# The state scan of a two-block kernel goes by token halves, with the last states carried over

### What does this kernel compute?

```python
def _L1_attn_ref(x, W_in, conv_w, conv_b, A_log, D, W_x, W_dt, b_dt, W_out):
    xz = x @ W_in.T
    xr, z = jnp.split(xz, 2, axis=-1)
    ...                                   # causal convolution of 4 taps over the tokens
    xs = jax.nn.silu(xc.transpose(0, 2, 1))
    x_dbl = xs @ W_x.T
    dt_r, b_sel, c_sel = jnp.split(x_dbl, [DT_RANK, DT_RANK + D_STATE], axis=-1)
    dt = jax.nn.softplus(dt_r @ W_dt.T + b_dt)
    a_diag = -jnp.exp(A_log)
    def step(h, inp):
        dt_t, b_t, c_t, x_t = inp
        a_bar = jnp.exp(dt_t[:, :, None] * a_diag)
        h = a_bar * h + (dt_t * x_t)[:, :, None] * b_t[:, None, :]
        y = jnp.einsum('bds,bs->bd', h, c_t) + D * x_t
        return (h, y)
    ...
    return y * jax.nn.silu(z) @ W_out.T

h = _layernorm(x) * (1 + ca) + sa
x = x + ga * _L1_attn_ref(h, ...)
h = _layernorm(x) * (1 + cb) + sb
x = x + gb * _L1_ffn_ref(h, ...)          # (h @ W_exp + b) -> butterfly -> gelu -> butterfly -> @ W_con
```

### What does the change do?

Each state is scanned in two rounds, one for each half of the tokens: rounds 0 to 15 are the 16 states of half 0, rounds 16 to 31 those of half 1. A scan instruction now has 512 tokens; GpSimd copies the last column of each state of half 0 to a small tile, and the scan of half 1 takes it as its initial value. GpSimd makes u for two channel tiles in one instruction, which keeps its size. The scanned states have a ring of three rounds. The decay takes one PSUM bank in place of two. The ways of summing are divided anew: of the 128 pairs of round and token tile VectorE adds 36, GpSimd adds 24, and 68 go through ScalarE and TensorE into PSUM. The gates, W_out products, last norm and up products of half 0 are placed by round number inside the rounds of half 1; what ScalarE keeps of the up products waits for its Gelu until the scan is over. After the scan, half 1's gates and W_out products come first, then half 0's down products around half 1's norm, then half 1's up and down products. In the front part, half 1's products with D and its C columns take other places and banks.

```diff
-    HRING, URING, ABANKS, OUT_BANKS = 8, 4, (4, 6), (4, 5)
-    TURN_BANKS, SUM_BANKS = (0, 1), (2, 3)
-    ADDED, SUMMED, POOLED, BEHIND = (0, 2, 4, 6), (1, 5), (3, 7), DTL + 1
-
-    Z_BANKS, Z_PLACE, Z_STEP = ((2, 3), (0, 1)), 90, 4
+    ROUNDS, HROUNDS, UPAIRS, BRING, SCALED = NH * S, 3, 4, 3, 6
+    A_BANKS, TURN_BANKS, SUM_BANKS = (6, 7), (4, 5), ({1: 0, 2: 1, 3: 2}, {1: 3, 3: 2})
+    YT_BANKS, OUT_BANKS, DOWN0_BANKS = ((0, 0), (0, 1)), ((1, 1), (6, 7)), (4, 5)
+
+    def way(q, j):
+
+        h, state = divmod(q, S)
+        if j == 0:
+            return "added"
+        if h == 0:
+            return "pooled" if j == 3 and state % 2 else "summed"
+        if j == 3 and state >= S // 2 and state % 2:
+            return "added"
+        return "pooled" if j == 2 else "summed"
+
+    ORDER = [(q, j) for q in range(ROUNDS) for j in range(NT // NH)]
+    ADDED, SUMMED, POOLED = ([qj for qj in ORDER if way(*qj) == name] for name in ("added", "summed", "pooled"))
+    TO_SCALE = [qj for qj in ORDER if way(*qj) != "added"]
+    MIXED = ((0, 3), (1, 3))
+    TILE_ORDER = (3, 1, 2, 0, 4, 5, 6, 7)
+    AT_YG = (18.0, 18.4, 18.8, 19.8)
+    AT_YT, AT_OUT = (18.9, 19.7, 20.5, 21.3), (19.4, 20.2, 21.0, 21.8)
+    AT_LN, AT_UP, UP_STEP = 22.5, 24.9, 0.8
...
+        carry = sb("carry", [P, S, DTL])
...
-        h_r = [part(T * i, T) for i in range(HRING - 1)] + [cos[:, :]]
-        bb = [part(T * (HRING - 1 + i), T) for i in range(2)]
+        h_r = [part(first, DTL * HALF).rearrange("p (d t) -> p d t", d=DTL) for first in (4 * T, 6 * T, 0)]
+        bb = [part(8 * T, HALF), part(8 * T + HALF, HALF), cos[:, 0:HALF]]
...
-            for h in range(NH):
-                wait(b_out[h], 1)
-
-            for s in range(S):
-                if s == 1:
-                    for h in range(NH):
-                        wait(dt_ready[h], DTL)
-                if s >= 2:
-                    wait(u_ready, (s - 1) * DTL)
-                bb_in[s % 2].step(sp.dma_start(bb[(s + 1) % 2], b_d[s].partition_broadcast(P)))
+            wait(w_con_ready, FT // 2)
+            for q in range(ROUNDS):
+                h, s = divmod(q, S)
+                if s == 0:
+                    wait(b_out[h], 1)
+                if q >= BRING:
+                    wait(u_ready, 2 * (q - BRING) + 2)
+                bb_in[q % BRING].step(sp.dma_start(bb[q % BRING], b_d[s:s + 1, half_cols(h)].rearrange(
+                    "a t -> (a t)").partition_broadcast(P)))
...
+            def steps_of_scan():
+
+                yield AT_LN + 0.3
+                inverse_root(3, 0)
+                yield AT_UP + 0.5
+                bias_x(0)
...
+            def carry_states(q):
+
+                pool.wait_ge(h_ready.sem, h_ready.at((q + 1) * DTL))
+                carried.step(pool.tensor_copy(carry[:, q, :], h_r[q % HROUNDS][:, :, HALF - 1]))
...
+            parts = due([steps_of_scan()])
+            for q in range(ROUNDS):
+                h, s = divmod(q, S)
+                pool.wait_ge(bb_in[q % BRING].sem, bb_in[q % BRING].at(q // BRING + 1))
+                for p in range(2):
+                    u = 2 * q + p
+                    if s == 0:
+                        pool.wait_ge(dtx_ready[h].sem, dtx_ready[h].at(2 * p + 2))
+                    if u >= UPAIRS:
+                        pool.wait_ge(h_ready.sem, h_ready.at(2 * (u - UPAIRS) + 2))
+                    u_ready.step(pool.tensor_tensor(u_r[u % UPAIRS], dtx[:, 2 * p:2 * p + 2, half_cols(h)],
+                                                    bb[q % BRING].unsqueeze(1).broadcast_to([P, 2, HALF]), ALU.mult))
+                    if p == 0 and 0 <= q - 2 < S:
+                        carry_states(q - 2)
+                    if p == 0 and q >= 3:
+                        add_scaled(q - 3)
+                    advance(parts, q - 1 + p / 2)
+            for q in range(ROUNDS - 3, ROUNDS):
+                add_scaled(q)
+            advance(parts, DONE - 1)
+
+            inverse_root(3, 1)
+            bias_x(1)
...
+            def scale_states(q, j):
+
+                if (q, j) not in TO_SCALE:
+                    return
+                m, i = TO_SCALE.index((q, j)), q // S * TH + j
+                wait(c_ready[q // S], 1)
+                wait(h_T, q * TH + j + 1)
+                if m >= SCALED:
+                    before = TO_SCALE[m - SCALED]
+                    if before in SUMMED:
+                        wait(y_summed, SUMMED.index(before) + 1)
+                    else:
+                        wait(y_pooled, POOLED.index(before) + 1)
+                y_scaled.step(A(scaled_t[m % SCALED], whole(TURN_BANKS[j % 2]), ACT.Copy, scale=c_t[:, i, q % S:q % S + 1]))
...
+            def steps_of_scan():
+
+                for k in range(TH):
+                    yield AT_YT[k] + 0.25
+                    turned_gated(k)
+                for i in range(TH):
+                    yield AT_LN + 0.5 + 0.2 * i
+                    wait(ln_ready[3][0], 1)
+                    (ln_even, ln_odd)[i % 2][3][0].step(A(normal[3][i], X[:, i], ACT.Identity,
+                                                          bias=norm[:, 5, i:i + 1], scale=norm[:, 4, i:i + 1]))
+                yield AT_LN + 1.9
+                norm_turned(3, 0)
+                for f in range(FT):
+                    yield AT_UP + UP_STEP * f + 0.35
+                    wait(f_psum, f + 1)
+                    f_kept.step(A(gl[0][f], whole(f % 2), ACT.Identity, bias=gelu_b[:, f:f + 1]))
...
             act.wait_ge(ev("a_exp"), 2)
-            for s in range(S):
+            parts = due([steps_of_scan()])
+            for q in range(ROUNDS):
+                h, s = divmod(q, S)
                 for d in range(DTL):
-                    n = s * DTL + d
+                    n = q * DTL + d
                     if n >= 2:
-                        act.wait_ge(h_ready.sem, h_ready.at(n - 1))
+                        wait(h_ready, n - 1)
                     if s == 0:
-                        for h in range(NH):
-                            wait(dt_ready[h], d + 1)
-                            wait(d_read[h], TH)
-                    a_ready.step(A(a_psum[n % 2], dt_t[:, d], ACT.Exp, scale=a_neg[:, s:s + 1]))
-                    if s == 0:
+                        wait(dt_ready[h], d + 1)
+                    a_ready.step(A(whole(A_BANKS[n % 2]), dt_t[:, d, half_cols(h)], ACT.Exp, scale=a_neg[:, s:s + 1]))
...
+                    if d == 0 and q >= 2:
+                        scale_states(q - 2, 3)
+                    if d >= 2 and q:
+                        scale_states(q - 1, d - 1)
+                    advance(parts, (n - 1) / DTL)
...
+            for k in range(TH, NT + 2):
+                if k < NT:
+                    z_ready.step(A(z_tiles[k], z_tiles[k], ACT.Silu))
+                if k >= TH + 2:
+                    turned_gated(k - 2)
+            for f in range(FT):
+                wait(f_kept, f + 1)
+                f_ready.step(A(gl[0][f], gl[0][f], ACT.Gelu))
+            norm_odd(3, 1)
+            norm_turned(3, 1)
+            for f in range(FT):
+                wait(f_psum, FT + f + 1)
+                f_ready.step(A(gl[1][f], whole(f % 4), ACT.Gelu, bias=gelu_b[:, f:f + 1]))
...
+            def add_y(q, j):
+
+                n, i = ADDED.index((q, j)), q // S * TH + j
+                wait(h_T, q * TH + j + 1)
+                if n and (q - 1, j) in ADDED or (q - 2, j) in ADDED:
+                    wait(y_added, n)
+                y_added.step(V.scalar_tensor_tensor(out=y_s[:, i], in0=whole(TURN_BANKS[j % 2]),
+                                                    scalar=c_t[:, i, q % S:q % S + 1], in1=y_s[:, i],
                                                     op0=ALU.mult, op1=ALU.add))
...
+            def gates_of_half():
+                for k in range(TH):
+                    yield AT_YG[k]
+                    gate(k)
+
+            def outputs_of_half():
+                for k in range(TH):
+                    yield AT_OUT[k] + 0.4
+                    add_output(k, OUT_BANKS[0][k % 2])
+                yield AT_LN
+                aggregate(3, 0)
+
+            parts = due([gates_of_half(), outputs_of_half()])
...
+                    first = carry[:, s, d:d + 1] if h else 0.0
+                    h_ready.step(V.tensor_tensor_scan(h_r[q % HROUNDS][:, d], whole(A_BANKS[n % 2]),
+                                                      u_r[n // 2 % UPAIRS][:, d % 2], first, ALU.mult, ALU.add))
+                    if q and d == 0:
+                        add_y(q - 1, 0)
+                    if q and d == 2 and (q - 1, 3) in ADDED:
+                        add_y(q - 1, 3)
+                    advance(parts, q + (d + 1) / DTL)
+            advance(parts, DONE - 1)
+            for j in (0, 3):
+                add_y(ROUNDS - 1, j)
...
-                    wait(dt_ready[1], DTL)
+                    wait(d_read[1], i - TH + 3)
...
+            def sum_states(q, j):
+
```

(160 more changed lines are left out.)

323 lines of the change are left out of this document (120 added, 203 removed).

### What did one profiled run look like?

How to read it: one execution, slowest core, us unless ns; L and a number is a source line. 1 busy time by engine, 2 the same in 40 slices (tenths; PEclk the granted TensorE clock), 3 DMA queues, 4 the chain that set the end, 5 groups by cost and what they waited for, 6 DMA issues and landing times.

```text
span 610.5 us, 9330 instructions; the slowest of 8 cores (606.2 to 610.5 us)
## 1 busy us (share of the span) xinstructions
PE 513.6 (84%) x3736; PEld 336.1 (55%) x3736; DVE 415.0 (68%) x617; ACT 286.3 (47%) x363; POOL 306.8 (50%) x237
## 2 busy tenths in 40 slices
PE   2999898999899998989989587776777765899997
PEld 2857664555557775654434254544444444574486
DVE  3367397989796225367476899999999999352011
ACT  0323014344336767646552756556556555545300
POOL 1000414999994011111105799999999997114000
PEclk9999599999899999999995767777777779999999
DMA  8964777000000000000002121121121110000001
GB/s 213 263 226 115 219 204 196 30 4 1 4 1 4 2 2 3 1 1 1 3 2 69 34 70 35 39 66 34 35 69 35 34 35 1 0 1 0 0 28 42
DMA packets 19888, 32.44 MB, mean 53 GB/s; under 512 B 4259, under 2 KB 12963, under 8 KB 19843
## 3 DMA queue, kind: packets, MB, share of 16 engines
q1 hardware_dynamic: 18614, 30.73, 18.3%
q10 hardware_dynamic: 1232, 1.12, 0.6%
HBM read 24.25 MB, written 1.21 MB: 42 GB/s over the span
## 4 chain that ended last, share of the span: by engine, by line
PE 47%; POOL 19%; DVE 16%; issue 10%; ACT 3%; DMA 3%; SPq 2%; DVEq 0%; ACTq 0%; POOLq 0%
POOL arena L771 14%; PE PS L1613 6%; DVE slots L1201 6%; PE PS L1569 5%; PE PS L1870 5%; PE PS L1582 4%; PE PS L1860 4%; POOL arena L760 3%; PE PS L1476 3%; PE PS L1426 3%; DVE arena L1365 3%; PE PS L1845 2%; DMA arena<-in_WqT 2%; DVE arena L1353 2%; PE PS L1717 1%
## 5 line engine op out<-in xcount | busy, mean ns | idle before, releaser
L771 POOL TENSOR_TENSOR arena<-arena 128x1024 f32<-128x1024 f32 x64 | 149.7, 2363 | 35.5 <-DMA arena<-b_d 30.8
L1820 PE MATMUL PS<-ident,arena 128*128 128x128 f32 x448 | 88.5, 336 | 54.5 <-DVE arena L1353 47.0
L1365 DVE TENSOR_TENSOR_SCAN arena<-PS,arena 128x1024 f32<-128x1024 f32 x56 | 127.1, 2276 | 3.0 <-ACT PS L979 3.0
L1820 PEld LDWEIGHTS PS<-ident,arena 128*128 128x128 f32 x448 | 64.6, 170 | 96.9 <-DVE arena L1353 36.8
L952 ACT ACTIVATE arena<-PS 128x1024 f32<-128x1024 f32 x72 | 73.6, 1024 | 71.2 <-PE PS L1582 54.4
L1201 DVE TENSOR_REDUCE slots<-PS 128x1 f32<-128x512 f32 (+3 forms) x152 | 93.1, 658 | 18.8 <-PE PS L1572 17.1
L979 ACT ACTIVATE PS<-arena,a_neg 128x1024 f32<-128x1024 f32 x64 | 71.3, 1115 | 5.5 <-DVE arena L1365 4.8
L1569 PE MATMUL PS<-arena 96*128 96x512 bf16 (+3 forms) x192 | 59.1, 345 | 7.0 <-DMA arena<-arena 2.2
L1582 PE MATMUL PS<-arena 99*128 99x128 bf16 x576 | 55.9, 221 | 0.2 <-DMA arena<-n_pieces 0.2
L727 POOL TENSOR_SCALAR norm<-mv 128x4 f32<-128x4 f32 x6 | 1.4, 229 | 104.3 <-DVE mv L1253 104.3
L1613 PE MATMUL PS<-arena 128*32 128x128 f32 x1152 | 51.4, 282 | 0.0
(11 more groups left out here) (233 smaller groups left out, 926.6 us busy)
## 6 DMA issues: line engine op xcount, KB each, us to landing
arena<-b_d SPq DMA_DIRECT2D x16, 512.0 KB, 4.7
arena<-arena SPq DMA_DIRECT2D x22, 192.0 KB
arena<-arena SPq DMA_DIRECT2D x22, 64.0 KB
z_first<-in_x SPq DMA_DIRECT2D x2, 512.0 KB, 7.7
arena<-in_WqT SPq DMA_DIRECT2D x1, 1024.0 KB, 11.9
arena<-in_WkT SPq DMA_DIRECT2D x1, 1024.0 KB, 15.4
w_in<-in_WvT SPq DMA_DIRECT2D x1, 1024.0 KB, 15.8
X<-in_L_ffn_W_expT SPq DMA_DIRECT2D x1, 1024.0 KB, 10.9
```

Source lines behind the costliest of these rows:

```text
L771: u_ready.step(pool.tensor_tensor(u_r[n % URING], dtx[:, d], bb[(s + 1) % 2], ALU.mult))
L1365: h_ready.step(V.tensor_tensor_scan(h_r[n % HRING], a_psum[n % 2], u_r[n % URING], 0.0, ALU.mult, ALU.add))
L1820: last = tr(PS[:, TURN_BANKS[n % len(TURN_BANKS)], d * P:(d + 1) * P], h_r[(s * DTL + d) % HRING][:, i * P:(i + 1) * P], ident[:, :])
```

### What were the times without the change?

| | before |
|---|---|
| median of the runs | 614.3 us |
| the profiled execution, its time | 612.24 us |
| its span on the slowest core | 610.5 us (the other cores 606.2 to 609.5) |
| PE busy | 513.6 us, 84% |
| VectorE (DVE) busy | 415.0 us, 68% |
| GpSimd (POOL) busy | 306.8 us, 50% |
| ScalarE (ACT) busy | 286.3 us, 47% |
| chain that ended last, shares | PE 47%, POOL 19%, DVE 16%, issue 10% |

### What did the forecast say?

VectorE, GpSimd and TensorE were taken as all nearly full in the scan stage, handing over every 1.2 us. Stage 12 us longer, start 3 earlier, part behind 28 shorter: 19 us less, 595 us, between 580 and 614.

### What happened to the run time?

Faster: a run takes 1.1% less time than it did.

The changed kernel takes 608.53 us (median of 20 runs), the kernel before 614.12 us: a ratio of 0.9888, 95% interval 0.9858 to 0.9918, so 1.1% faster where 3.1% was forecast. In some executions the cores of one die show a lower granted clock whatever the kernel, and take longer; the ratios and means leave these out, and on the chip of the last two experiments nearly all were of this kind. The profiled execution took 609.48 us.

A forecast was written before the change was run, and what follows sets the result against it.

The forecast's parts named there:

- Shorter behind the scan: After the scan: four W_out tiles 9 us, half the up products 11, half 0's norm chain 8; 28 us less, 66 remain.
- the last add at 517 us: End of the old scan stage as the forecast read it: 180 us from the first scan at 337 us.
- A start 3 us earlier: Before the scan stage: the first scan was to start 3 us earlier.
- A scan stage of 192 us, 12 more than before: Scan stage: VectorE 181 to 189 us, GpSimd 194, TensorE about 190 at the old clock, handing over every 1.2 us.
- The way to the other side that the forecast named: Scan stage: TensorE's and ScalarE's queues stall each other, rounds 7 us not 6, stage 224, time 627 us; slower 0.12.
- TensorE's added work inside the scan: Scan stage: 36 more sums, 52 us, and half the W_out and up products, 18 us; TensorE's 123 us become about 190.
- The 36 more sums on TensorE: Scan stage: two matmul records per sum, 1.45 us each at the mixed clock, 52 us.
- The scan at half length: VectorE in the scan stage: 128 scans of half the length at 1.14 to 1.20 us, 146 to 154 us.

The follow-up runs named there:

- the last two experiments: Changed kernel with W_out products one step later, and with that, GpSimd's first product held back and tile 0's gate on GpSimd: 614.13 and 603.95 us.
- three small edits: Changed kernel with GpSimd's first u product behind half 1's dt x products, tile 0's gate on GpSimd and W_out products one step later: 603.95 us.

### Why was the prediction wrong: the direction and most of the gain behind the scan came, the scan stage and the slowest core did not?

The forecast was 595 us, 19 less; measured were 608.5 us, 5.6 less.

- **Shorter behind the scan: right in the main.** Half of the W_out and up products and one norm chain with its waits were to leave the end, 94 us becoming 66. From the end of the last scan 93.7 us became 69.9 on the slowest core and 67.1 on the fastest, 24 and 27 us less where 28 were forecast. With half 0's work put back behind the scan the kernel took 630.4 us, 2.7% more than the kernel before, so the halving alone gains nothing and the gain comes with the placing. (15 us of that loss lie behind the scan, and I put them down to that kernel's order there; its scan stage was no longer than before on a core without the first of the waits below.) The forecast's 180 us from the first scan to "the last add at 517 us" misread the chain: four adds follow, the last at 524.9 us. As 517 us lies beside the end of the last scan, that changes nothing in the sum.
- **A start 3 us earlier: wrong as one number for all cores.** The first scan starts 9 us earlier on the fastest core and 1 us earlier on the slowest of the profiled execution (325.9 to 336.5 us over the cores, 334.8 to 337.4 before).
- **A scan stage of 192 us, 12 more than before: the step that failed.** It took 195.2 us on the fastest core and 201.1 on the slowest, 16 and 22 us more than before. The forecast summed what each engine has to do and took rounds of 6 us, as if every handover between the engines were hidden. The sum itself was close: VectorE's 128 scans took 152 us (146 to 154 were given), and with three small edits, all of them to waits or order or the engine of one instruction, the stage took 185 to 188 us on the cores of another chip with a granted clock of 0.96 or more. The way to the other side that the forecast named, in-order queues stalling each other, came in part: rounds 18 to 24 took 8 us each on the mean in place of 5.4, most of the others 5.1 to 6. What it left out were three waits that the change creates or leaves in place:
  - *VectorE's products of two SBUF tensors held while GpSimd works, at the start.* Where GpSimd's first product (dt x times B) started before VectorE's last products dt x of half 1, one or two of these took 2.5 to 2.8 us each in place of 0.69, TensorE stood and went to the lower clock, and the decays of the first round, with z copies between them, came late: half 0's scans spread over 88.5 to 89.4 us on four cores and 82.6 to 84.1 on the other four. The time is that of the slowest core, so one such core is enough. With GpSimd's first product held back until the last dt x product the kernel took 602.0 us (ratio 0.9825 in place of 0.9888), half 0's scans took 82.9 to 84.6 us on all cores, and the mean of the slowest core fell by 5.6 us. The kernel before has the same hold on every core (a dt x product of 1.8 to 2.8 us), so it is not new; some cores of the changed kernel escape it.
  - *The same hold on one gate, inside the scan.* The gate of tile 0 took 5.8 us on every core in place of 0.7. Done by GpSimd it took 1.3 us, but half 1's scans shrank by only about 2 us, as the rounds behind grew. Together with the wait for GpSimd's first product it gave 601.4 us, and 3.1 us less on the mean of the cores than that wait alone; the two gains add to less than forecast.
  - *TensorE's in-order wait for ScalarE before each W_out product.* It stood 7.1 us in all, the states' turns behind it came late, and VectorE's adds waited for those, 8.2 us in all. With each W_out product one step later, and the norm and up products 0.4 of a round later, on another chip, TensorE's wait was 0.5 us, VectorE's 3.3, and half 1's scans spread over 103.2 to 104.6 us in place of 109.2 to 111.3.
- **TensorE's added work inside the scan: priced too high.** The forecast counted the up products among TensorE's load of a stage that is nearly full. The six rounds with most of these are 0.9 us longer together than the same rounds without them. The 36 more sums on TensorE, given as 52 us at the old clock and less at a higher one, cost 27: all 68 took 72 us (1.06 us each, at a granted clock of 0.98 in half 1's scans) against 45 us for the 32 of before (1.41 us each).
- **The scan at half length: nearly right.** 1.14 to 1.20 us were given; 1.20 us were measured, and 1.26 with a carried state, 4 us over 64 of them.

The main cause of the measured outcome: on the slowest core the part behind the last scan shrank by 23.8 us, but the scan stage grew by 21.7 us where 12 were forecast. It grew because half 0's work stretched half 1's scans from 91 us (with that work behind the scan) to 110 us, and because half 0's scans took 6 us more on the cores where a dt x product was held at their start. Of the stretch of 18.9 us on one core, from the first start of half 1's scans to their last end, VectorE was held for 5.1 us on one gate, worked 5.4 us on what it had been given, and stood 8.4 us longer, waiting for TensorE and ScalarE. On the fastest core the stage grew by 15.8 us only, and it ended 19.9 us earlier than the slowest core of before, near what was forecast for all.

The Trainium skill, SBUF — State Buffer, section "SBUF: two separate sides", describes a pair of ports that VectorE and GpSimd share under an exclusive lock, taken by a VectorE instruction with two SBUF inputs and held for a whole instruction. The traces agree: such an instruction is held while GpSimd works (5.8 us, and 0.69 us with GpSimd at rest), and one that reads PSUM is not (0.66 to 0.69 us). They show more than one GpSimd instruction's length, though: the gate waited through three that ran on end, 5.8 us, and here the measurement decides.

What stays open: how much of the W_out edit's 6 us of scan comes back as time, since its runs gave no ratio to the kernel before; how much the gate's edit gives by itself; and why core 4 came to this place 7 us late; in the kernel before one core came 2 to 5 us later than the others.

### What carries over to other kernels?

When work is placed inside a full stage, sum the engines' work, and then look at each new instruction for what it waits for in its engine's queue: an operand made by another engine just before stops everything behind it, and one more step between maker and user gave back about 6 us of scan here. Look too at which VectorE instructions read two SBUF tensors while GpSimd is busy on end: give them to GpSimd, let them read PSUM, or hold GpSimd's start for them. On eight cores a gain that only some cores get is lost in the slowest, so read the spans of all cores and what parts them before believing the page of one.

### What did the runs show that I had not expected?

- A VectorE product of two SBUF tensors of 128x512 took 5.75 to 5.78 us in place of 0.69 while GpSimd ran three instructions without a gap, and went on only when GpSimd paused.
- A scan with an initial value from SBUF takes 1.26 us for 512 columns, with a constant 1.20 us.
- Eight groups of up products of 1.7 us each, placed in seven rounds, cost those rounds almost nothing, 0.9 us over six of them, while four groups of W_out products of 1.97 us, each with a wait for its operand, made theirs longer by several us.
